# Statistics pass on POOL: the identity addition three graphs ahead, before the power and small products of two graphs ahead

## The chip, the cores and the metric

The kernel runs on all eight cores of one Trainium2 chip, one program for all of them, without communication between the cores. The metric is the device time in microseconds of the slowest core. Everything is float32 on the outside.

## The reference, cut to what matters

The input is 32 graphs of 512 nodes with 256 features each (`x`) and a weighted adjacency matrix 512 x 512 per graph (`adj`). Four layers follow one another, each with a residual: a graph convolution with batch norm, a masked attention with 8 heads, a layer of neighbour sums with an MLP, and a graph attention with 4 heads. Only the first concerns the change:

```python
h = relu(layernorm(x))
A = adj + eye(N)
deg = A.sum(axis=-1)
dis = where(isinf(deg ** -0.5), 0.0, deg ** -0.5)
A_hat = dis[:, :, None] * A * dis[:, None, :]
out = einsum('bmn,bnh->bmh', A_hat, h @ W.T + b)
flat = out.reshape(B * N, H)                  # all 32 graphs
flat = (flat - flat.mean(0)) * rsqrt(flat.var(0) + 1e-5) * bn_weight + bn_bias
x = x + relu(flat) + res_weight * h
```

Mean and variance of the batch norm go over the rows of all 32 graphs, so every core needs statistics of all of them.

## The kernel before, in words

Each core owns 4 of the 32 graphs (at places 0, 8, 16 and 24 of its own order), but works through all 32 in a first, statistics pass: it forms the aggregate A_hat h of each graph, and adds up its Gram matrix, from which mean and variance follow. It stores pre-norm outputs of its own graphs alone. Then a second pass runs the remaining layers on the 4 own graphs, in orders written out by hand. The change does not touch the second pass.

In the statistics pass the nodes of a graph are four tiles of 128 rows. The loop `first_pass` runs on every engine over n = -3 to 33, and on each engine calls a list of parts in a fixed order; a part given with the number `ahead` works on graph n + ahead. So the order of each engine's queue is the order of its list, and semaphores tie the lists together. `ABUF` is 3: adjacency tiles (`c_at`, by turns two halves of `pT` and `p3T`) and x tiles have three buffers; most small columns have two, and all of these columns are parts of the tensor `diag`, as the trace names them.

For one graph, in order of dependence:

- SP, `load_at`, `load_x` (L498, L489): loads adjacency (two transfers of 512 KB) and x (512 KB), three graphs ahead. A buffer is free again when DVE has made the low parts and the pair sums of the graph three before.
- POOL, `add_eye` (L686): adds the identity to the four diagonal blocks in place, 128x512 elements. It signals `c_eye`.
- DVE, `c_stats` (L1035), `pair_sums` (L1082, waits for `c_eye`), `column_sums` (L1089), `c_mean_var` (L1045): statistics of x, and the adjacency added over its four tiles in two steps (128x1024, then 128x512).
- PE, `degree_sum` (L1511): eight small matmuls of the column sums, the degrees. It is the last part of PE's list, two graphs ahead.
- POOL, `spread` (L694, L695): two additions on 128x4 columns, minus the mean and variance plus epsilon.
- DVE, `degrees` (L1054, L1055, L1057), the last but two parts of DVE's list: guards empty rows.
- POOL, `chain`: the power -1/2 of variances and degrees (L663, 128x8), and then small products on 128x4 columns, L710, (L712 for own graphs,) L714, L715, L717. L710, L714 and L717 each wait for the result before them. The last signals `c_chain_ok`.
- ACT, `at_high` (L800): the adjacency rounded to its high part, after `c_eye`; DVE, `at_low` (L1064), twice: the remainder. Both one graph ahead.
- ACT, `norm` (L808): normalises x with the chain's columns, one graph ahead; `hs_high` (L827, L829): the high part of the result; DVE, `hs_low` (L1070, L1072): the remainder.
- PE, `aggregate` (L1526): 48 matmuls of high and low parts; ACT, `take_y` (L840): takes the four results out of PSUM; PE, `add_gram` (L1537).
- POOL, `keep_r` (L722): keeps one column of the results, of the graph before.
- For own graphs: transposes (L1553), a linear layer (L1566, L1109), the residual on DVE (L1098) behind the degrees, and stores.

DVE's list in one round is: c_stats (2 ahead), pair_sums (2), at_low first half (1), column_sums (2), c_mean_var (2), at_low second half (1), hs_low (1), degrees (2), for own graphs the residual (1).

Of the kernel before, what the change touches and what calls it, by code (L numbers as in the profile page):

```python
# [157 lines left out]
def gnn_stack(nc, x, adjT, w0T, b0, b0_col, bn_w, bn_b, res_w, wqT, wkT, wvT, woT, bo, eps, w1, b1, rms_w, w2, b2,  # L158
# [4 lines left out]
    with ctx:  # L163
# [290 lines left out]
        def second_pass(order, steps):  # L454

            assert {token.partition(":")[0] for token in order} <= set(steps)
            for token in order:
                name, _, g = token.partition(":")
                steps[name](int(g))

        def first_pass(eng, parts):

            for n in range(-ABUF, G + 2):
                for ahead, part in parts:
                    if 0 <= n + ahead < G:
                        part(n + ahead)
# [156 lines left out]
        def _(pool):  # L623
# [97 lines left out]
                pool.wait_ge(*y_ok.upto(g, T))  # L721
                nc.gpsimd.tensor_copy(r_all[:, g, :], y_s[:, g % 2, :, D]).then_inc(r_ok.sem, 1)  # L722

            first_pass(pool, [(2, add_eye), (-1, keep_r), (2, spread), (2, chain)])
            pool.wait_ge(bn_steps.sem, BN_VAR)
            power(bn_c[:, 3, :], bn_c[:, 2, :], K).then_inc(bn_pow.sem, 1)
            late_consts()
# [287 lines left out]
        def _(dve):  # L1015
# [264 lines left out]
            def a_max(j, p):  # L1280

                chunk, t = divmod(j, T)
                two_heads = 2 * chunk + p

                def f(g):
                    _, n = a_unit(U_NAT + 2 * j + p)
                    dve.wait_ge(*a_filled[p].upto(g, n + 1))
                    nc.vector.tensor_reduce(minus_max[:, t * H1 + 2 * two_heads:t * H1 + 2 * two_heads + 2], pair[p][:, :, :], AX.X, ALU.max,  # L1288
                                            negate=True).then_inc(a_copied[p].sem, 1)
                return f  # L1290
# [618 lines left out]
```

## Time and profile before

| | |
|---|---|
| median of 3 runs | 951.65 us (951.58 to 955.46) |
| the profiled execution | 953.58 us |
| its slowest core, core 3: span | 951.8 us |
| spans of the eight cores | 941.8 to 951.8 us |
| busy, share of the span | PE 88%, PE weight loads 71%, DVE 67%, ACT 50%, POOL 35% |
| the statistics pass | up to about 362 us |

The profile takes one execution apart on its slowest core. PE stands for TensorE, DVE for VectorE, ACT for ScalarE, POOL for GpSimd, SP for the engine that issues the loads here. A row of a timeline gives the start, the duration, the engine, the line in the kernel, the operation and its tiles; in brackets the idle time before it and what ended it. Spans on POOL are rough.

### The profile page before, as it was taken

What the parts mean: (1) busy time and instruction counts of PE and PEld (TensorE: products, weight loads), DVE (VectorE), ACT (ScalarE), POOL (GpSimd) and SP (SyncE); (2) the same over time, 40 slices, a digit from 0 to 9 for tenths busy, and PEclk for the clock granted to TensorE, in tenths of its full rate; (3) what the DMA queues carried; (4) which work ended last, traced back from release to release, by engine and by line L of the source; (5) the groups of instructions that cost most, each with busy time, mean ns of one, the idle gap of its engine ahead of it and who ended that gap; (6) DMA issues with size and microseconds to landing.
All of it is one profiled execution on the core that took longest, in us unless ns stands there. A gap on an engine that the chain in (4) does not pass through costs nothing.

```text
span 951.8 us, 13769 instructions; the slowest of 8 cores (941.8 to 951.8 us)
## 1 busy us (share of the span) xinstructions
PE 833.6 (88%) x4923; PEld 675.3 (71%) x4923; DVE 640.5 (67%) x1275; ACT 475.5 (50%) x842; POOL 333.7 (35%) x438
## 2 busy tenths in 40 slices
PE   1999999989999999199788859978999899999997
PEld 1989898989998988076356535755677666878867
DVE  3767776777677773648767687887598659645435
ACT  3667767776677664011641447243860476144120
POOL 2434545444544441401511474024630067015010
PEclk9999999999999999599999989998999899999999
DMA  7448854354554431053007010610018000200000
GB/s 215 155 156 257 221 171 160 134 156 155 160 173 155 156 133 45 23 140 61 0 11 190 1 44 1 155 48 20 1 26 197 23 1 1 68 0 1 23 0 23
DMA packets 55427, 87.08 MB, mean 91 GB/s; under 512 B 4896, under 2 KB 26272, under 8 KB 55360
## 3 DMA queue, kind: packets, MB, share of 16 engines
q1 hardware_dynamic: 55360, 86.21, 31.2%
q8 instruction: 39, 0.64, 0.3%
q14 instruction: 28, 0.23, 0.1%
HBM read 67.25 MB, written 6.29 MB: 77 GB/s over the span
## 4 chain that ended last, share of the span: by engine, by line
PE 41%; DVE 20%; issue 16%; POOL 15%; ACT 5%; SPq 1%; DMA 1%; POOLq 0%; DVEq 0%; ACTq 0%
PE bank L1780 6%; POOL diag L663 5%; PE bank L1847 5%; PE pair L1526 4%; PE obank L1706 4%; PE pair L1501 3%; PE bank L1501 3%; DVE minus_max L1288 3%; POOL diag L694 3%; DVE pT L1277 2%; PE bank L1860 2%; PE bank L1736 2%; POOL pT L686 2%; DVE row_buf L1089 2%; PE pair L1692 2%
## 5 line engine op out<-in xcount | busy, mean ns | idle before, releaser
L758 POOL TENSOR_TENSOR pT<-pT,node_edge 128x1024 f32<-128x1024 f32 x32 | 75.1, 2357 | 136.9 <-ACT pT L870 136.8
L1526 PE MATMUL pair<-w_room,k_parts 128*128 128x258 f32 x768 | 108.1, 295 | 13.4 <-issue 13.4
L1526 PE MATMUL pair<-wqkv_s,q_parts 128*128 128x258 f32 x768 | 106.5, 293 | 7.0 <-issue 7.0
L1526 PEld LDWEIGHTS pair<-w_room,k_parts 128*128 128x128 f32 x768 | 99.1, 195 | 15.2 <-issue 15.0
L1526 PEld LDWEIGHTS pair<-wqkv_s,q_parts 128*128 128x128 f32 x768 | 98.2, 194 | 7.5 <-issue 7.5
L870 ACT ACTIVATE pT<-pair 128x1024 f32<-128x1024 f32 x64 | 64.2, 1026 | 67.8 <-PE pair L1692 48.7
L840 ACT ACTIVATE y_s<-pair,diag 128x257 f32<-128x257 f32 x128 | 59.1, 468 | 72.5 <-PE pair L1526 72.4
L1288 DVE TENSOR_REDUCE minus_max<-pair 128x2 f32<-128x1024 f32 x64 | 75.5, 1217 | 17.9 <-PE pair L1667 17.6
L1706 PE MATMUL obank<-pT,v 128*64 128x512 f32 x256 | 66.7, 647 | 23.7 <-DVE pT L1277 18.9
L663 POOL TENSOR_TENSOR diag<-diag,minus_half 128x8 f32<-128x8 f32 x32 | 57.5, 1798 | 75.2 <-DVE diag L1057 75.2
L808 ACT ACTIVATE b_at<-hid,diag 128x256 f32<-128x256 f32 x128 | 66.8, 593 | 31.0 <-POOL diag L717 30.9
L1537 PE MATMUL obank<-y_s 128*128 128x258 f32 x256 | 76.6, 381 | 0.0
L1277 DVE TENSOR_TENSOR pT<-pT,node_edge 128x1024 f32<-128x1024 f32 x32 | 53.9, 1695 | 32.1 <-ACT pT L870 32.0
L694 POOL TENSOR_TENSOR diag<-diag,minus_one 128x4 f32<-128x4 f32 x32 | 33.9, 1061 | 105.6 <-DVE diag L1045 105.6
L1082 DVE TENSOR_TENSOR att1T<-pT 128x1024 f32<-128x1024 f32 x22 | 27.0, 1225 | 55.1 <-POOL pT L686 55.1
L1860 PE MATMUL bank<-sel 128*128 128x512 f32 x210 | 59.8, 418 | 0.0
L1706 PEld LDWEIGHTS obank<-pT,v 128*64 128x64 f32 x256 | 16.9, 143 | 57.9 <-DVE pT L1277 26.8
L1780 PE MATMUL bank<-w_s,hid 128*128 128x256 f32 x256 | 57.9, 383 | 0.0
L1847 PEld LDWEIGHTS bank<-v,p3T 128*128 128x128 f32 x448 | 52.5, 192 | 4.8 <-DVE p3T L1447 3.1
L1537 PEld LDWEIGHTS bank<-y_s 128*128 128x128 f32 x256 | 48.5, 189 | 7.2
L1780 PEld LDWEIGHTS bank<-w_s,hid 128*128 128x128 f32 x256 | 47.8, 190 | 8.1 <-issue 1.7
L1847 PE MATMUL bank<-v,p3T 128*128 128x65 f32 x448 | 52.8, 274 | 0.6 <-DVE p3T L1447 0.6
(234 smaller groups left out, 1758.9 us busy)
## 6 DMA issues: line engine op xcount, KB each, us to landing
pT<-in_adjT SPq DMA_DIRECT2D x44, 512.0 KB, 5.7
hid<-in_x SPq DMA_DIRECT2D x32, 512.0 KB, 7.4
p3T<-in_adjT SPq DMA_DIRECT2D x20, 512.0 KB, 5.6
a_at<-in_adjT SPq DMA_DIRECT2D x8, 512.0 KB, 4.9
b_at<-in_adjT SPq DMA_DIRECT2D x8, 512.0 KB, 5.2
k_parts<-high_parts SPq DMA_DIRECT2D x32, 128.0 KB, 2.5
q_parts<-high_parts SPq DMA_DIRECT2D x32, 128.0 KB, 5.0
x_res<-hid SPq DMA_DIRECT2D x4, 512.0 KB, 6.1
```

The source lines that it names most:

```text
L663: return nc.gpsimd.tensor_tensor(out_ap, in_ap, minus_half[:, 0:n], ALU.pow)
L758: nc.gpsimd.tensor_tensor(half, half, node_edge[:, 0:2, :], ALU.mult).then_inc(a_masked[0].sem, 1)
L808: i = nc.scalar.activation(c_hs[:, t, :], c_x[g % ABUF][:, t, :], ACT.Relu, bias=c_shift[:, g % 2, t:t + 1], scale=c_scale[:, g % 2, t:t + 1])
L870: nc.scalar.activation(dst, pair[p][:, :, :], func, **more).then_inc(a_copied[p].sem, 1)
L1277: nc.vector.tensor_tensor(half, half, node_edge[:, 2:4, :], ALU.mult).then_inc(a_masked[1].sem, 1)
L1288: nc.vector.tensor_reduce(minus_max[:, t * H1 + 2 * two_heads:t * H1 + 2 * two_heads + 2], pair[p][:, :, :], AX.X, ALU.max, negate=True).t ...
L1526: i = nc.tensor.matmul(agg_sum[t], c_parts[g % 2][:, a, k, t * P:(t + 1) * P], c_hs_parts[g % 2][:, b, k, :], start=k == 0 and n == 0, sto ...
L1537: i = nc.tensor.matmul(gram[k], y[:, k * P:(k + 1) * P], y[:, k * P:YC], start=g == 0 and t == 0, stop=g == G - 1 and t == T - 1)
L1706: last = nc.tensor.matmul(obank[2 * DH1 * i:2 * DH1 * (i + 1), :], two_heads[:, DH1 * i:DH1 * (i + 2)], pT[:, i, k, :], start=k == 0, stop ...
L1780: i = nc.tensor.matmul(dst[:, (t % 2) * D:(t % 2 + 1) * D], hid[:, k, t * P:(t + 1) * P], w2_s[:, k, :], start=k == 0, stop=k == KH - 1)
L1847: i = nc.tensor.matmul(dst[:, t * w:(t + 1) * w], probs[:, k, t * P:(t + 1) * P], v3[:, k * H3 + h, :], start=k == 0, stop=k == T - 1)
L1860: nc.tensor.matmul(into, sel3[:, 0, :], sel3[:, :, :].rearrange("p h n -> p (h n)"), start=True, stop=True)
```

## The change

One list on POOL gets another order, and one part of it another lead. Per round, POOL ran: add_eye of graph n+2, keep_r of n-1, spread of n+2, chain of n+2. Now it runs: keep_r of n-1, spread of n+2, add_eye of n+3, chain of n+2. No instruction is added or taken away, and no other engine's list changes.

```diff
-            first_pass(pool, [(2, add_eye), (-1, keep_r), (2, spread), (2, chain)])
+            first_pass(pool, [(-1, keep_r), (2, spread), (3, add_eye), (2, chain)])
```

The moved part is:

```python
def add_eye(g):
    pool.wait_ge(*c_at_in[g % ABUF].upto(g // ABUF, 2))
    d = diagonal(c_at[g % ABUF])
    nc.gpsimd.tensor_tensor(d, d, ident[:, None, :].broadcast_to([P, T, P]), ALU.add).then_inc(c_eye.sem, 1)
```

## Rows read from the trace of the kernel before

**Rows 1.** Stretches: busy us (instructions) per engine, granted clock, DMA share, GB/s.

```profile
234.00:256.00 22.00, 20.87 (x149) 20.33 (x149) 15.89 (x45) 15.20 (x32) 9.92 (x18) 0.92 0.45 144
256.00:276.00 20.00, 18.10 (x140) 17.57 (x140) 14.74 (x39) 14.13 (x30) 9.90 (x18) 1.00 0.50 160
```

**Rows 2.** Waits, 40 to 360 us: waiter <- releaser, us, times, longest.

```profile
DVE att1T L1082 <- POOL pT L686: 52.6, 20, 3.0
```

**Rows 3.** Timeline of POOL: start us, us, engine line op out<-in [idle before].

```profile
227.61 1.65 POOL L663 TENSOR_TENSOR diag<-diag,minus_half 128x8 f32<-128x8 f32 x1 [5.20 <-DVE diag L1057]
229.42 0.20 POOL L710 TENSOR_TENSOR diag<-diag 128x4 f32<-128x4 f32 x1 [0.17 <-POOL diag L663]
229.70 0.20 POOL L714 TENSOR_TENSOR diag<-diag 128x4 f32<-128x4 f32 x1
...
230.00 0.20 POOL L717 TENSOR_TENSOR diag<-diag 128x4 f32<-128x4 f32 x1
230.16 1.28 POOL L686 TENSOR_TENSOR p3T<-p3T,ident 128x512 f32<-128x512 f32 x1
...
234.80 1.08 POOL L694 TENSOR_TENSOR diag<-diag,minus_one 128x4 f32<-128x4 f32 x1 [3.24 <-DVE diag L1045]
...
237.85 1.65 POOL L663 TENSOR_TENSOR diag<-diag,minus_half 128x8 f32<-128x8 f32 x1 [1.81 <-DVE diag L1057]
```

**Rows 4.** Timeline of DVE over the same period.

```profile
227.45 1.40 DVE L1035 BATCH_NORM_STATS2 diag<-hid 128x6 f32<-128x256 f32 x4
231.47 1.23 DVE L1082 TENSOR_TENSOR att1T<-p3T 128x1024 f32<-128x1024 f32 x1 [2.62 <-POOL p3T L686]
232.61 1.22 DVE L1064 TENSOR_TENSOR k_parts<-pT,k_parts 128x1024 fp32r<-128x1024 f32 x1
233.74 0.69 DVE L1089 TENSOR_TENSOR row_buf<-att1T 128x512 f32<-128x512 f32 x1
234.35 0.37 DVE L1045 BATCH_NORM_AGGREGATE diag<-diag 128x2 f32<-128x6 f32 x4
234.63 1.20 DVE L1064 TENSOR_TENSOR k_parts<-pT,k_parts 128x1024 fp32r<-128x1024 f32 x1
235.74 0.16 DVE L1070 TENSOR_TENSOR w_room<-diag,w_room 128x4 fp32r<-128x4 f32 x1
```

**Rows 5.** Timeline of ACT over the same period: norm and high parts.

```profile
230.24 2.09 ACT L808 ACTIVATE b_at<-hid,diag 128x256 f32<-128x256 f32 x4 [1.03 <-POOL diag L717]
...
232.69 1.71 ACT L829 ACTIVATE w_room<-b_at,diag 128x256 fp32r<-128x256 f32 x4
```

**Rows 6.** Timeline of PE over the same period.

```profile
227.00 3.15 PE L1526 MATMUL pair<-wqkv_s,q_parts 128*128 128x258 f32 x24
...
235.52 0.95 PE L1511 MATMUL bank<-ones,row_buf 128*128 128x1 f32 x8
237.60 2.66 PE L1526 MATMUL pair<-w_room,k_parts 128*128 128x258 f32 x14 [1.13 <-issue]
```

**Rows 7.** Timelines of POOL and DVE where two operations meet.

```profile
202.74 2.63 POOL L663 TENSOR_TENSOR diag<-diag,minus_half 128x8 f32<-128x8 f32 x1 [1.81 <-DVE diag L1057]
...
202.58 1.28 DVE L1098 SCALAR_TENSOR_TENSOR hid<-a_xr,resw_s,hid 128x1024 f32<-128x1024 f32 x1
...
578.72 2.37 POOL L742 TENSOR_TENSOR x_mid<-x_mid,b_s 128x1024 f32<-128x1024 f32 x1
...
579.03 2.61 DVE L1303 TENSOR_TENSOR att1T<-att1T,rden 128x512 f32<-128x512 f32 x1
```

**Rows 8.** Loads of the adjacency: time to landing, all 64, and one issue.

```profile
DMA to landing us min/median/max: 3.6/5.7/13.3
...
235.86 0.88 SPq L498 DMA_DIRECT2D pT<-in_adjT  x2
```

**Rows 9.** Timeline of POOL: first and last L694 of 30 after start-up.

```profile
36.92 1.09 POOL L694 TENSOR_TENSOR diag<-diag,minus_one 128x4 f32<-128x4 f32 x1 [3.37 <-DVE diag L1045]
...
352.80 1.08 POOL L694 TENSOR_TENSOR diag<-diag,minus_one 128x4 f32<-128x4 f32 x1 [3.24 <-DVE diag L1045]
```

## The prediction

> **What bounds the kernel now.** I read the stretches first. The change touches only the statistics pass, which ends at about 362 us of a span of 951.8; what follows is not edited and can only shift. In a steady stretch TensorE (PE) is 91% busy at the full granted clock of 1.00, VectorE (DVE) 74%, and GpSimd (POOL) 50% (18.10, 14.74 and 9.90 of 20 us) [rows 1]. So PE is close to the limit, but it isn't the limit: its rows show 9.47 us of work for one graph (227.00 to the end of the degree matmuls at 236.47), and then 1.13 us of idle time [rows 6].
>
> The view of waits says where the rest goes. DVE's pair sums (L1082) wait for the identity addition (L686) 20 times for 52.6 us in one pair of buffers alone, 2.6 us each time [rows 2]. The timelines of one period show why [rows 3, 4]. I measure a period from one start of the degree power (L663) to the next: 227.61 to 237.85, 10.24 us. It is a closed ring. The power and the small products end at 230.20; the identity addition stands behind them in POOL's queue, 230.16 to 231.44; the pair sums start at 231.47; DVE then works without a gap until the next degrees release the next power at 237.85. In numbers: 2.59 for the chain on POOL, 1.28 for the addition, 6.4 for DVE.
>
> A second ring runs beside it, through ScalarE (ACT) [rows 5]: the chain's last product ends at 230.20, norm runs from 230.24, the high parts are ready at 234.40, DVE's low parts start 0.07 later at the earliest, and from their start to the next power are 2.11 us (235.74 to 237.85). So from the end of the chain to the next power are 0.04 + 4.16 + 0.07 + 2.11 = 6.38 us, with 2.59 for the chain 8.97 us: 1.27 shorter than the ring that rules today. PE is the third candidate, at about 9.5 us.
>
> **The periods.** From the first to the last start of L694 (mean part of the spread) after start-up are 315.88 us and 29 periods [rows 9]. By their starts, 20 of them take 10.24 us; 3 take 11.24, since DVE's residual (L1098) of an own graph stands ahead; 2 take 11.19, one of them the stretch in which the granted clock is 0.92 [rows 1]; 4 take 13.6 to 14.0, in which the own graph's linear layer fills PE. The last six are PE's: a shorter ring elsewhere doesn't shorten them.
>
> **The change, part by part.** Removed: the addition (1.28 us) between POOL's chain and the pair sums. Moved: one L686 per graph, with its wait for the load of its tile. It now stands behind spread and ahead of the chain, and one graph further ahead. It issues no DMA. keep_r and spread move one place up, at no cost: keep_r's copy waits for an output of the graph before, which is ready already (it starts at once behind the addition).
>
> Its new place: L694 of spread ends at 235.88, L695 takes 0.2 more, and POOL is idle until the power at 237.85 [rows 3]: 1.8 us are free for 1.28. If ACT's part has become late (below) there is more room still, since DVE then waits. The new wait is that for the load: the chain is queued behind it, and norm on ACT waits for the chain. The load is issued at 235.86 when DVE has taken the low parts, and lands 5.7 us later by the median (13.3 the longest, in start-up) [rows 8]. It is wanted behind the spread one period later, at about 246.1, so the landing may take 10 us and 4.5 are slack. I cost it at nothing; what a landing takes beyond 10 us, the chain would take whole.
>
> **What the freed pair sums run into.** This is the decisive step. POOL's small additions take 0.20 us alone, but the L694 that meets DVE's low parts (L1064, 234.63 to 235.83) takes 1.08, from 234.80 to 235.88: it comes through when the DVE instruction ends [rows 3, 4]. The power, too: 2.63 instead of 1.65 us when it starts 0.16 behind the residual (202.58) [rows 3, 7]. And it goes the other way: an elementwise product of DVE (L1303), started inside POOL's 2.37 us addition L742, takes 2.61 and ends 0.55 us after POOL's [rows 7]. So a POOL operation and a DVE operation with two SBUF inputs exclude each other. The Trainium skill says the same (SBUF — State Buffer, Who interferes with whom): a VectorE instruction with two SBUF inputs contends with a GpSimd instruction that reads SBUF, and the one that issues first holds the port for its whole length. By that rule the change isn't the pure gain that the removed wait suggests; the trace agrees, by the rows just named.
>
> Today the addition's place protects the chain: while the chain runs, DVE does its c_stats (one input; the power beside it keeps its 1.65) and then waits for POOL. After the change the pair sums start at once behind c_stats, and three DVE instructions with two SBUF inputs pass the chain: pair sums, low parts, column sums. By start to start they take 231.47 to 232.61, 1.14; 1.13; and 0.61 [rows 4]. The chain's products each wait for the one before by a semaphore (229.42 to 229.70 is 0.28 for one), so DVE has its next instruction going before POOL's next product asks. Worked out for the same period:
> - pair sums free at the end of c_stats, 228.80 (c_stats starts at 227.45 and takes 1.40, less the usual overlap). If the power holds the port up to its end they start at 229.26; if only while it reads its 8 elements, at 228.80. They end at 230.40 or 229.94, and the product L710 (asking since 229.42) comes through.
> - low parts, 1.13: to 231.53 or 231.07; then L714.
> - column sums, 0.61: to 232.14 or 231.68; then L715 and L717, 0.35 together: the chain ends at 232.50 or 232.05 instead of 230.20.
>
> So the chain takes 4.89 or 4.44 us instead of 2.59, and with the 6.38 behind it the second ring takes 11.27 or 10.82 us. It becomes the bound, 1.03 or 0.58 us above today's 10.24. DVE's own work does not grow, it only changes where it waits (for ACT's high parts, not for POOL). PE idles about 1.6 instead of 1.1 us per period or less. Which end? Nearest to "held" is L742, which kept DVE out to its end; nearest to "not held" is the short L694: it came through at 235.8, and DVE's L1070 still started at 235.74, with no gap behind the low parts [rows 3, 4]. The power is long as the one and reads as little as the other, so I take the middle, 0.80. By the Trainium skill's rule of the whole length (same page and section) it would be the upper end.
>
> **The sum.** 20 ordinary periods and 3 with the residual (its 1.0 us stands ahead of the power in both kernels) gain 0.80 each: 23 x 0.80 = 18.4 us; the six of PE at most 0.1 us each, 0.3 together. Against the profiled execution (953.58 us, span 951.8) this is 972.3; against the median of the runs shown, which is 1.9 lower, 951.65 + 18.7 = 970.4. The bounds: 23 x 0.58 = 13.3 gives 965.0, 23 x 1.03 + 0.4 = 24.1 gives 975.8.
>
> **The rivals.**
> 1. PE becomes the bound (faster). If the chain meets DVE without loss, the second ring takes 8.97 and PE's 9.5 rules: 20 x 0.74 = 14.8 less, the three with the residual 1.2 less each: -18.4, 933. For it: all of the wait does go. Against it: the collisions L694 and L1098, which appear whenever two such operations meet.
> 2. POOL gets through in one go: only the pair sums delay the chain, to an end near 231.2 (L710 at 230.40, then 0.28, 0.30 and 0.20). The ring takes 3.57 + 6.38 = 9.95, and the time falls by 23 x 0.29 = 6.7 to 945, or by less, up to no change. Against it: 0.28 between products, and DVE with no gap between its own.
> 3. The clock (much slower). PE's idle time grows, and after one such idle time the granted clock of a 22 us stretch was 0.92 [rows 1], 1.8 us of PE time. One such loss in each period makes 9.47 + 1.8 = 11.3, which the new ring still covers. But if one period in five ran at the lower level of 1.2 instead of 2.4 GHz, its 9.3 us of matmuls would last twice as long, 18.6 instead of 11: 4 or 5 x 7.5 us on top of the forecast, 1000 to 1008.
> 4. The load is late: the addition waits for its tile with the chain behind it. It decides from a landing time of 10 us, against 5.7 at the median [rows 8]. 1 us late in ten periods: +10 on top, 980.
>
> **How the numbers follow.** Forecast 0.70; rival 1 0.11; rival 2 0.08; rival 3 0.05; rival 4 0.06. Predicted is the forecast's own 970.4. The range takes its bounds, a margin of 8 us below (an overlap between chain and DVE that I count as lost), and rival 4 above: 957 to 983. It leaves out rivals 1 to 3, some 0.2 with what they share. A measurement of this kernel can tell some 0.5%, 4.8 us, from no change. Faster by more: rival 1 and half of rival 2, 0.15; within: 0.06; slower: 0.79.
>
> **What would show it.** In the trace after: L1082 no longer waits for L686; the products L710, L714 or L715 are up to 1.1 us long or the chain L663 to L717 takes 4.4 to 4.9; ordinary periods are 10.8 to 11.3; DVE waits for ACT (L829) ahead of L1070; PE idles 1.5 or more per graph. It would be wrong if the products keep their 0.20 (then rival 1), if L715 and L717 get through with L714 (then nearer to rival 2), or if L686 shows a wait for a DMA in the steady periods (rival 4).

## The result and the profile after

The changed kernel takes 968.39 us (median of 4 runs, 965.90 to 973.45), against 952.46 us for the kernel before in the same comparison (4 runs, 951.58 to 955.46). The ratio is 1.0161, with a 95% interval of 1.0128 to 1.0194: slower by 1.6%. Some executions of any of these kernels run in a slower state, with a lower clock on the cores of one die; the medians and ratios here and below leave them out. The profiled execution took 966.23 us, its slowest core is core 0 with a span of 964.4 us, and the spans of the cores go from 957.0 to 964.4. Stated against the execution profiled before, the span has grown by 12.6 us, from 951.8.

All rows of this section are of the changed kernel, on core 0, unless another is named. Two periods between 252 and 273 us, in the view of stretches (columns as in [rows 1]):

```profile
251.90:273.10 21.20, 18.93 (x145) 18.37 (x145) 15.21 (x41) 14.46 (x31) 13.37 (x18) 1.00 0.46 148
```

The work per graph of PE and DVE is about the same as in [rows 1]; POOL is busy 6.7 us per graph instead of about 5.0, with the same nine instructions. The view of waits from 40 to 370 us, largest first:

```profile
...
ACT b_at L808 <- POOL diag L717: 55.7, 24, 4.0
DVE w_room L1070 <- ACT w_room L829: 37.4, 12, 4.4
...
DVE wqkv_s L1070 <- ACT wqkv_s L829: 34.1, 12, 4.3
```

No L1082 appears in it. In the kernel before it waited in both tensors of the adjacency, for the 52.6 us of [rows 2] and for

```profile
DVE att1T L1082 <- POOL p3T L686: 23.4, 9, 2.7
```

together 76.0 us in 29 periods, and all of that is gone. DVE waits for ACT's high parts instead, in both of the buffers that these take by turns, 71.5 us in 24 periods. The timelines of one ordinary period, the first behind those of an own graph as the one of [rows 3] is, show who made ACT late. POOL:

```profile
241.47 1.65 POOL L663 TENSOR_TENSOR diag<-diag,minus_half 128x8 f32<-128x8 f32 x1 [6.25 <-DVE diag L1057]
243.29 0.60 POOL L710 TENSOR_TENSOR diag<-diag 128x4 f32<-128x4 f32 x1 [0.17 <-POOL diag L663]
243.97 1.06 POOL L714 TENSOR_TENSOR diag<-diag 128x4 f32<-128x4 f32 x1
244.98 0.65 POOL L715 TENSOR_TENSOR diag<-diag,h_shift 128x4 f32<-128x4 f32 x1
245.58 0.20 POOL L717 TENSOR_TENSOR diag<-diag 128x4 f32<-128x4 f32 x1
...
247.15 1.28 POOL L686 TENSOR_TENSOR pT<-pT,ident 128x512 f32<-128x512 f32 x1
252.07 1.65 POOL L663 TENSOR_TENSOR diag<-diag,minus_half 128x8 f32<-128x8 f32 x1 [3.64 <-DVE diag L1057]
```

DVE beside it:

```profile
241.31 1.39 DVE L1035 BATCH_NORM_STATS2 diag<-hid 128x6 f32<-128x256 f32 x4
242.62 1.21 DVE L1082 TENSOR_TENSOR att1T<-p3T 128x1024 f32<-128x1024 f32 x1
243.75 1.22 DVE L1064 TENSOR_TENSOR k_parts<-pT,k_parts 128x1024 fp32r<-128x1024 f32 x1
244.88 0.68 DVE L1089 TENSOR_TENSOR row_buf<-att1T 128x512 f32<-128x512 f32 x1
...
249.98 0.17 DVE L1070 TENSOR_TENSOR w_room<-diag,w_room 128x4 fp32r<-128x4 f32 x1 [3.00 <-ACT w_room L829]
```

L710 ends (243.89) just after the pair sums (243.83), L714 (245.03) just after the low parts (244.97), L715 (245.63) just after the column sums (245.56). Three products that took 0.20 us in [rows 3] take 0.60, 1.06 and 0.65. The chain takes 241.47 to 245.78, 4.31 us instead of 2.59, and the period 10.60 instead of 10.24. ACT and PE in the same period:

```profile
245.81 2.08 ACT L808 ACTIVATE b_at<-hid,diag 128x256 f32<-128x256 f32 x4 [2.75 <-POOL diag L717]
```

```profile
251.83 3.15 PE L1526 MATMUL pair<-w_room,k_parts 128*128 128x258 f32 x24 [1.52 <-issue]
262.43 3.13 PE L1526 MATMUL pair<-wqkv_s,q_parts 128*128 128x258 f32 x24 [1.13 <-issue]
```

ACT starts norm 0.03 us behind the chain, as before, but has waited 2.75 us for it instead of 1.03 [rows 5]. PE idles 1.52 us instead of the 1.13 of [rows 6]. Both are the first period behind an own graph; in the periods that follow PE idles 1.13 us, and in the kernel before it idled 0.76 to 0.81 in most of them, as in this row of its core 3:

```profile
269.26 3.15 PE L1526 MATMUL pair<-wqkv_s,q_parts 128*128 128x258 f32 x24 [0.76 <-issue]
```

So PE's idle time per graph grows by about as much as the period, 0.36 us.

The start-up shows the same thing more strongly. Core 3, the second chain of the kernel before, POOL:

```profile
28.82 2.63 POOL L663 TENSOR_TENSOR diag<-diag,minus_half 128x8 f32<-128x8 f32 x1 [4.08 <-DVE diag L1057]
...
32.11 0.20 POOL L717 TENSOR_TENSOR diag<-diag 128x4 f32<-128x4 f32 x1
```

and of the changed kernel on the same core, POOL and then DVE:

```profile
31.20 2.63 POOL L663 TENSOR_TENSOR diag<-diag,minus_half 128x8 f32<-128x8 f32 x1 [8.50 <-DVE diag L1057]
33.91 3.04 POOL L710 TENSOR_TENSOR diag<-diag 128x4 f32<-128x4 f32 x1
...
37.18 1.18 POOL L715 TENSOR_TENSOR diag<-diag,h_shift 128x4 f32<-128x4 f32 x1
38.31 0.19 POOL L717 TENSOR_TENSOR diag<-diag 128x4 f32<-128x4 f32 x1
```

```profile
33.95 1.21 DVE L1082 TENSOR_TENSOR att1T<-p3T 128x1024 f32<-128x1024 f32 x1
35.08 1.22 DVE L1064 TENSOR_TENSOR k_parts<-pT,k_parts 128x1024 fp32r<-128x1024 f32 x1
36.21 0.68 DVE L1089 TENSOR_TENSOR row_buf<-att1T 128x512 f32<-128x512 f32 x1
```

This chain takes 7.30 us (31.20 to 38.50) instead of 3.49. The chain before it took 5.55 instead of 2.53 on this core.

To see where the time went I took the starts of all 32 powers (L663) from the timelines of all eight cores, and the median over the cores of three parts: up to the start of the fourth power, the 28 periods from there to the last power, and the rest of the span. The last column is the period that occurs most often.

| us | start-up | 28 periods | rest | ordinary period |
|---|---|---|---|---|
| before | 52.8 | 302.3 | 592.6 | 10.25 |
| after | 59.6 | 311.1 | 589.6 | 10.60 |
| difference | +6.8 | +8.8 | -3.0 | +0.35 |

The three differences add up to 12.6 us. In the rest the cores of one execution differ by more than these 3 us (588.2 to 596.0 before, 588.0 to 591.4 after), so I don't read it as an effect of the change.

### The profile page after: what moved, and what is told of

It is laid out like the page before. It is cut to its first block, busy times and chain, and to the rows that moved or that the text cites. A ratio compares the mean times of both kernels' runs of the same rounds, so it can differ in the third digit from the quotient of the medians.

```text
span 964.4 us, 13769 instructions; the slowest of 8 cores (957.0 to 964.4 us)
## 1 busy us (share of the span) xinstructions
PE 840.7 (87%) x4923; PEld 685.8 (71%) x4923; DVE 640.6 (66%) x1275; ACT 472.7 (49%) x842; POOL 380.9 (39%) x438
## 3 DMA queue, kind: packets, MB, share of 16 engines
HBM read 67.25 MB, written 6.29 MB: 76 GB/s over the span
## 4 chain that ended last, share of the span: by engine, by line
PE 51%; DVE 16%; issue 14%; POOL 10%; ACT 6%; SPq 1%; DMA 1%; POOLq 0%; DVEq 0%; ACTq 0%
PE pair L1526 11%; PE bank L1780 6%; PE bank L1847 4%; PE obank L1706 3%; PE pair L1501 3%; PE obank L1537 3%; PE bank L1501 3%; DVE minus_max L1288 3%; POOL diag L663 3%; PE bank L1736 2%; DVE pT L1277 2%; PE bank L1860 2%; PE pair L1692 2%; PE bank L1511 2%; PE bank L1537 1%
## 5 line engine op out<-in xcount | busy, mean ns | idle before, releaser
L1526 PE MATMUL pair<-w_room,k_parts 128*128 128x258 f32 x768 | 112.2, 302 | 14.2 <-issue 14.2
L1526 PE MATMUL pair<-wqkv_s,q_parts 128*128 128x258 f32 x768 | 112.4, 304 | 10.5 <-issue 10.5
L1526 PEld LDWEIGHTS pair<-w_room,k_parts 128*128 128x128 f32 x768 | 103.0, 203 | 15.2 <-issue 15.0
L1526 PEld LDWEIGHTS pair<-wqkv_s,q_parts 128*128 128x128 f32 x768 | 104.0, 206 | 11.0 <-issue 11.0
L663 POOL TENSOR_TENSOR diag<-diag,minus_half 128x8 f32<-128x8 f32 x32 | 54.6, 1707 | 135.7 <-DVE diag L1057 135.7
L1277 DVE TENSOR_TENSOR pT<-pT,node_edge 128x1024 f32<-128x1024 f32 x32 | 50.9, 1604 | 32.8 <-ACT pT L870 32.7
L1860 PE MATMUL bank<-sel 128*128 128x512 f32 x210 | 57.7, 406 | 0.0
L1035 DVE BATCH_NORM_STATS2 diag<-hid 128x6 f32<-128x256 f32 x128 | 44.6, 411 | 9.8 <-DMA hid<-in_x 9.8
```

The source lines that it names most:

```text
L663: return nc.gpsimd.tensor_tensor(out_ap, in_ap, minus_half[:, 0:n], ALU.pow)
L1277: nc.vector.tensor_tensor(half, half, node_edge[:, 2:4, :], ALU.mult).then_inc(a_masked[1].sem, 1)
L1526: i = nc.tensor.matmul(agg_sum[t], c_parts[g % 2][:, a, k, t * P:(t + 1) * P], c_hs_parts[g % 2][:, b, k, :], start=k == 0 and n == 0, sto ...
L1860: nc.tensor.matmul(into, sel3[:, 0, :], sel3[:, :, :].rearrange("p h n -> p (h n)"), start=True, stop=True)
```

## The experiments

All kernels but the one before are the changed kernel with the edit shown, in part shortened. The question was whether the loss is the port collision of DVE's pair sums with POOL's chain, or something else: a smaller lead of DVE, the addition's new place, PE's clock. One comparison table first; ratios are against the kernel before in the same comparison (its medians there are 952.5 to 954.9 us), so small differences are read from the ratios; the other columns are those of the table above.

| kernel | median us (runs) | ratio, 95% interval | start-up | 28 periods | ordinary |
|---|---|---|---|---|---|
| after | 968.39 (4) | 1.0161, 1.0128 to 1.0194 | 59.6 | 311.1 | 10.60 |
| guard | 947.87 (9) | 0.9935, 0.9910 to 0.9960 | 52.6 | 296.1 | 10.13 |
| reduce | 944.94 (8) | 0.9913, 0.9881 to 0.9944 | 52.6 | 292.7 | 10.01 |
| swap | 976.15 (3) | 1.0227, 1.0189 to 1.0265 | 59.2 | 315.7 | 10.71 |
| hybrid | 965.30 (4) | 1.0120, 1.0076 to 1.0163 | 52.8 | 314.2 | 10.60 |
| split | 957.83 (11) | 1.0037, 1.0018 to 1.0056 | 52.6 | 308.1 | 10.44 or 10.60 |
| split_res | 958.17 (12) | 1.0041, 1.0024 to 1.0059 | 51.7 | 307.8 | 10.44 or 10.60 |
| split_mean | 929.66 (5) | 0.9750, 0.9725 to 0.9774 | 52.2 | 278.6 | 9.31 to 9.36 |

### guard: the pair sums wait for the chain

```diff
 def pair_sums(g):
     dve.wait_ge(*c_eye.upto(g, 1))
     if g > 0:
         dve.wait_ge(*c_col_ok.upto(g, 0))
+        dve.wait_ge(*c_chain_ok.upto(g - 1, 1))
```

> The changed kernel, with one wait more: DVE's pair sums of graph g (L1082) wait until POOL's chain of graph g-1 is through. Theory A (the port): in the changed kernel the power and small products take 4.31 us from the start of L663 to the end of L717 instead of 2.59, only because three two-input operations of DVE pass them. Held back, the chain takes 2.6 us again, without the identity addition in the ring; the ring through ACT is 2.6 + 6.3 = 8.9 us, PE's 9.5 us per graph become the bound, ordinary periods are 9.5 to 9.7, and the time is 930 to 940 us, 1.5 to 2.2% below the kernel before. Rival B (what the change costs is the order on POOL itself, or later work on ACT and PE, not the port): a wait more on DVE can't help, periods stay at 10.6 or more and the time at 966 to 975.

Measured: 947.87 us, 0.9935. A wait was added, and the kernel takes 2.1% less time than the changed one (947.87 / 968.39), and less than the kernel before. On core 4 the chain is short again, POOL:

```profile
262.90 1.65 POOL L663 TENSOR_TENSOR diag<-diag,minus_half 128x8 f32<-128x8 f32 x1 [1.42 <-DVE diag L1057]
...
265.31 0.20 POOL L717 TENSOR_TENSOR diag<-diag 128x4 f32<-128x4 f32 x1
```

So the pair sums' early start is what made the chain long. But the gain is smaller than expected: the time is not 930 to 940 and the period not 9.5 to 9.7 us, but 10.13. The missing part is a second collision. The addition of the same kernel, one period earlier, and DVE's remainder of norm (hs_low) at that moment:

```profile
260.03 1.45 POOL L686 TENSOR_TENSOR pT<-pT,ident 128x512 f32<-128x512 f32 x1
```

```profile
259.86 2.70 DVE L1072 SCALAR_TENSOR_TENSOR wqkv_s<-b_at,diag,wqkv_s 128x256 fp32r<-128x256 f32 x4
```

The four instructions of L1072 take 2.70 us, with the addition between them; in the kernel after, where the addition runs while DVE waits, they take 1.66. The degrees and the next power stand behind them, so that 1.04 us goes into the period: 3.04 us from the start of L1072 to the next power (259.86 to 262.90) instead of 2.00 (250.07 to 252.07 in the changed kernel). With the 7.09 from the power to the next L1072 (262.90 to 269.99) the period is 10.13; without the collision it would be 9.09, less than PE's work.

### reduce: the pair sums with one input, without a wait

```diff
-nc.vector.tensor_tensor(c_pair_sum, at[:, 0:K], at[:, K:T], ALU.add)
+nc.vector.tensor_reduce(c_pair_sum, at.rearrange("p (a k) n -> p k n a", a=2), AX.X, ALU.add)
```

> The changed kernel, with DVE's pair sums computed by a reduction over pairs (one SBUF input, 2048 elements per partition read) instead of an addition of two inputs. DVE does more: L1082 should take 2.2 to 2.4 us instead of 1.21. No wait is added. Theory A (the port): the reduction doesn't keep POOL out, and it covers the whole chain, so L710, L714 and L715 are back at 0.20 us, the chain at 2.6, ordinary periods at 9.5 to 9.7, and the time at 930 to 942 us. Rival B (not the port): DVE's list is 1.0 to 1.2 us longer and nothing is gained, periods of 10.6 or more, 966 us or slower.

Measured: 944.94 us, 0.9913, a little more than the 930 to 942 expected. DVE's pair sums take 2.33 us instead of 1.21 and start as early as in the changed kernel, yet nothing of the chain is held up. Core 2, POOL and then DVE:

```profile
261.63 1.65 POOL L663 TENSOR_TENSOR diag<-diag,minus_half 128x8 f32<-128x8 f32 x1 [1.95 <-DVE diag L1057]
...
264.02 0.20 POOL L717 TENSOR_TENSOR diag<-diag 128x4 f32<-128x4 f32 x1
...
268.41 1.27 POOL L686 TENSOR_TENSOR pT<-pT,ident 128x512 f32<-128x512 f32 x1
```

```profile
262.78 2.33 DVE L1082 TENSOR_REDUCE att1T<-pT 128x1024 f32<-128x2048 f32 x1
...
268.43 1.28 DVE L1070 TENSOR_TENSOR w_room<-diag,w_room 128x4 fp32r<-128x4 f32 x1 [0.19 <-ACT w_room L829]
```

Guard alone could be read as a matter of DVE's order in time. This run excludes that: no wait, more work on DVE, and still 2.4% less time than the changed kernel (944.94 / 968.39). What matters is the second SBUF input. The second collision is here too, from the other side: L1070, started 0.02 us behind the addition, takes 1.28 instead of 0.16. The period is the chain's 2.59, the 6.29 from there to the next power in the changed kernel, and these 1.12: 10.00, measured 10.01.

### swap: mean and variance ahead of the column sums

```diff
-(1, at_low 0), (2, column_sums), (2, c_mean_var), (1, at_low 1)
+(1, at_low 0), (2, c_mean_var), (2, column_sums), (1, at_low 1)
```

> The changed kernel, with the order of two parts on DVE exchanged: c_mean_var (one input, L1045) ahead of column_sums (two inputs, L1089). The same instructions and waits. Theory A (the port): the column sums no longer pass the chain between L714 and L715, the chain is 0.4 to 0.6 us shorter (3.7 to 3.9 instead of 4.31), ordinary periods 10.0 to 10.2 instead of 10.60, the time 955 to 962 us. Rival B (not the port): no difference to the changed kernel, 966 to 970.

Measured: 976.15 us, 1.0227. Slower, not faster: a miss. Core 3, POOL:

```profile
268.00 0.19 POOL L715 TENSOR_TENSOR diag<-diag,h_shift 128x4 f32<-128x4 f32 x1
268.15 0.76 POOL L717 TENSOR_TENSOR diag<-diag 128x4 f32<-128x4 f32 x1
```

DVE's L1045 (one input) gives POOL a gap of 0.29 us, 267.91 to 268.20. L715 passes in it, but L717 waits for L715's result and asks at 268.15; the column sums start at 268.20 and end at 268.85, and L717 ends at 268.91, just behind them. The chain takes 4.42 us, 0.11 more than in the changed kernel, and the ordinary period 10.71, 0.11 more. One gap for one product is worth nothing while another product stands behind it. 19 such periods make 2.1 of the 4.6 us that the 28 periods have grown by; the rest goes with a lower granted clock (last section): of the 152 periods of the eight cores outside those of own graphs 46 have a mean clock below 0.90, against 16 in the changed kernel.

### hybrid: the old order on POOL for the first rounds

```diff
-first_pass(pool, [(-1, keep_r), (2, spread), (3, add_eye), (2, chain)])
+# n < 2: (2, add_eye), (-1, keep_r), (2, spread), (2, chain)
+# n = 2: add_eye of n+2 first, then as below
+# n > 2: (-1, keep_r), (2, spread), (3, add_eye), (2, chain)
```

> The changed kernel, with the order of the kernel before on POOL in the rounds up to the second graph (n below 2), and the new order from there. It asks how much of the loss lies in start-up: in the changed kernel the powers of graphs 1 to 3 come later and the fourth power of the slowest cores starts some 8 us later than before (62.0 instead of 53.6 us on core 3), in part with one product L710 of 3.04 us. Theory S (the order causes this, as the chain meets DVE's operations there too): the fourth power starts at 53 to 56 us, ordinary periods stay 10.60, the time is 959 to 964 us. Rival L (the loads of the first microseconds, which differ between executions, cause it): 966 to 970 us and a start-up as in the changed kernel.

Measured: 965.30 us, 1.0120, slightly above the 959 to 964 expected. The start-up is back at 52.8 us, so those 6.8 us come from the order of the first rounds and from nothing that is loaded or set up there. But only about 3 of them arrive at the end: the 28 periods grow from 311.1 to 314.2. The first period in the new order takes 11.62 us on core 0, 1.0 more than an ordinary one. The other 2 us go with the granted clock: of the 152 periods of the eight cores outside those of own graphs 29 have a mean clock below 0.90, against 16 in the changed kernel, and take about 11.2 us instead of 10.60. Of the 24 sets of three periods around an own graph 14 take 36.8 us or more instead of 35.7, against 7. Why the clock is lower more often here isn't shown. The intervals of this kernel and the changed one overlap.

### split and split_res: pair sums beside the power

```diff
 def c_stats(g):                       # one of four bn_stats
-    for t in range(T): bn_stats(t)
+    bn_stats(0)
+def c_stats_rest(g): bn_stats(1), bn_stats(2), bn_stats(3)
-[(2, c_stats), (2, pair_sums), (1, at_low 0), ...
+[(2, c_stats), (2, pair_sums), (2, c_stats_rest), (1, at_low 0), ...
```

split_res also moves the residual of own graphs to behind c_stats_rest.

> The changed kernel, with DVE's c_stats cut in two: the first of its four bn_stats, then the pair sums, then the other three. The same instructions, no wait added. It follows from two readings: in the changed kernel the power (L663) keeps its 1.65 us though the pair sums run beside its second half, so a power seems to need the port only at its start; and the small products need 0.9 us without a two-input operation of DVE. Here the pair sums (1.13) fall beside the power and the three bn_stats (1.0) beside the products. Theory A (port, and the power needs it only at its start): L663 1.65, L710 to L717 0.20 each, chain 2.6 us, ordinary periods at PE's bound of 9.5 to 9.7, since DVE's list is 7.7 us plus at most 1.3 for the addition; time 932 to 941 us. Rival (the power needs the port at its end too, or DVE's pair sums are held until it ends): L663 above 1.65 or L1082 above 1.25, chain 3.0 to 3.7, periods 10 to 10.3, time 945 to 955.

> As the kernel with c_stats cut in two, and besides the residual of an own graph (L1098, two inputs, 1.28 us) is moved on DVE from behind the degrees to behind the three bn_stats of the next round, so that it doesn't meet the power. Where the residual stood ahead of the power, the power took 2.63 or DVE waited for ACT's own_norm with the chain behind. Expected: the period with the residual falls from 11.1 to 10.1 or less, 3 times in the pass, so 2 to 4 us less than the kernel with c_stats cut alone: 929 to 938 us. Rival: the later store and load of x (L489 waits for the residual) costs it back; then no difference between the two, and a c_stats that waits for its load.

Measured: 957.83 and 958.17 us, 1.0037 and 1.0041, where 932 to 941 and 929 to 938 had been expected: a miss. The start-up is back at 52.6 us, but the 28 periods lose only 3.0 of the 8.8 us that the change had added. Five lines are added to the kernel, so that pair sums, low parts and degrees are L1087, L1069 and L1062 here. Split, core 1, DVE and then POOL:

```profile
261.05 1.21 DVE L1087 TENSOR_TENSOR att1T<-p3T 128x1024 f32<-128x1024 f32 x1
262.18 1.07 DVE L1040 BATCH_NORM_STATS2 diag<-hid 128x6 f32<-128x256 f32 x3
263.17 1.21 DVE L1069 TENSOR_TENSOR q_parts<-pT,q_parts 128x1024 fp32r<-128x1024 f32 x1
```

```profile
260.88 1.65 POOL L663 TENSOR_TENSOR diag<-diag,minus_half 128x8 f32<-128x8 f32 x1 [3.49 <-DVE diag L1062]
262.70 0.20 POOL L710 TENSOR_TENSOR diag<-diag 128x4 f32<-128x4 f32 x1 [0.17 <-POOL diag L663]
262.98 0.20 POOL L714 TENSOR_TENSOR diag<-diag 128x4 f32<-128x4 f32 x1
263.13 1.30 POOL L715 TENSOR_TENSOR diag<-diag,h_shift 128x4 f32<-128x4 f32 x1
264.39 0.65 POOL L717 TENSOR_TENSOR diag<-diag 128x4 f32<-128x4 f32 x1
```

The rows show two things. The pair sums start 0.17 us behind the power and take 1.21 us, the power 1.65: neither is held up, though both lie on top of each other for the whole of the pair sums. And two products pass during the one-input statistics, but the third, started 0.04 us ahead of the low parts (263.13 and 263.17), ends only with them: it takes 1.30, and the fourth, beside the column sums, 0.65. The chain is 4.16 us long (260.88 to 265.04). With the 6.29 behind it that is 10.45, and the periods are 10.44 or 10.60. Moving the residual changed nothing that can be measured. That is the time that its rival gave, but not for the rival's reason: no wait of the statistics for a load appears between 40 and 370 us. The period with the residual takes 10.88 instead of 10.96 us, where 1.0 us less had been expected.

### guard_small_eye and after_small_eye: the addition without its size

```diff
-tensor_tensor(diagonal(c_at), diagonal(c_at), ident, ALU.add)      # 128x512
+tensor_tensor(c_at[:, 0, 0:T], c_at[:, 0, 0:T], ident[:, 0:T], ALU.add)   # 128x4
```

> The kernel in which the pair sums wait for the chain, with the identity addition (L686, 128x512) replaced by an addition on 128x4: the identity is left out. It asks what keeps that kernel at periods of 10.13 us though its chain is back at 2.6. Theory C (a second collision): with the chain in time, DVE's low parts of the scaled rows (L1070, L1072) fall beside the addition, which takes the port for 1.3 us (L1072 2.70 instead of 1.67 for four); without it periods fall to PE's bound, 9.5 to 9.7. Rival (the wait itself, or DVE's list, is the limit): periods stay at 10.1.

> The changed kernel, with the identity addition (L686, 128x512) replaced by an addition on 128x4: the identity is left out. In the changed kernel the addition runs while DVE waits for ACT, so theory A expects nothing of it there: chain 4.31, ordinary periods 10.60 as in the changed kernel. Rival (the addition's new place costs something by itself): shorter periods, by up to 1.3 us.

These kernels add only four of the identity's columns, so they leave it out and compute something else. Measured: 927.20 us and 966.53 us, one run each. With the guard, the addition costs some 20 us (947.87 - 927.20; 296.1 against 276.7 us in the 28 periods): the ordinary period falls from 10.13 to 9.32 or 9.47, PE's work. In the changed kernel it costs nothing: the period stays 10.60. So the changed kernel is bound by the chain and what follows it, and the guarded one by the second collision.

### split_mean and split_mean_small_eye: room for the whole chain

The power takes care of itself beside the pair sums; what the chain needs is 0.8 us behind it (229.42 to 230.20 in [rows 3]) in which DVE has one input. In split the one-input statistics last only 0.47 us from the start of L710 (262.70) to that of the low parts (263.17). L1045 (0.37, one input) can stand there too, and its result releases spread and the next addition earlier. The edit is shown against split:

```diff
-[(2, c_stats), (2, pair_sums), (2, c_stats_rest), (1, at_low 0), (2, column_sums), (2, c_mean_var), ...
+[(2, c_stats), (2, pair_sums), (2, c_stats_rest), (2, c_mean_var), (1, at_low 0), (2, column_sums), ...
```

> As the kernel with c_stats cut in two, and c_mean_var (one input) moved on DVE ahead of the first low parts. In the kernel with c_stats cut, L715 asked for the port 0.04 us after DVE's low parts had begun (263.13 against 263.17) and took 1.30 us, and L717 then met the column sums. c_mean_var's 0.28 us in between should let both through. Theory A: L710 to L717 0.20 each, chain 2.6 us, ordinary periods between PE's bound of 9.4 (seen with the identity left out) and 9.8, the time 932 to 942 us, faster than both kernels. Rival (the identity addition L686, which must now fall beside two-input operations of DVE's list, or waits for its load, gives it back): chain 2.6 but periods of 10.0 or more, 944 us or slower.

> The same kernel with the identity addition replaced by one on 128x4: the identity is left out. It gives the floor of this order. Theory A: periods of 9.3 to 9.5 and 925 to 930 us, as when the pair sums waited for the chain and the identity was left out. If the kernel with the whole addition has the same periods, the addition is hidden there; the difference per period is what it costs.

Measured: 929.66 us, 0.9750 (0.9725 to 0.9774), a little less than the 932 to 942 expected, and 927.31 us for the one run with the small addition. Split_mean leaves nothing of the computation out, and beats both kernels. Core 0, POOL in a period of an own graph, which has one product more, and DVE:

```profile
261.15 1.65 POOL L663 TENSOR_TENSOR diag<-diag,minus_half 128x8 f32<-128x8 f32 x1 [2.52 <-DVE diag L1062]
...
263.57 0.20 POOL L717 TENSOR_TENSOR diag<-diag 128x4 f32<-128x4 f32 x1
...
265.66 2.27 POOL L686 TENSOR_TENSOR p3T<-p3T,ident 128x512 f32<-128x512 f32 x1
```

```profile
261.33 1.21 DVE L1087 TENSOR_TENSOR att1T<-pT 128x1024 f32<-128x1024 f32 x1
262.45 1.07 DVE L1040 BATCH_NORM_STATS2 diag<-hid 128x6 f32<-128x256 f32 x3
263.56 0.38 DVE L1050 BATCH_NORM_AGGREGATE diag<-diag 128x2 f32<-128x6 f32 x4
263.85 1.19 DVE L1069 TENSOR_TENSOR q_parts<-pT,q_parts 128x1024 fp32r<-128x1024 f32 x1
```

The chain ends at 263.77, before the low parts start at 263.85. The addition starts 2.1 us behind the chain's last product, earlier than in guard, and meets DVE's second low parts (2.27 us instead of 1.28); it is over at 267.93. It costs nothing that shows, as the run with the small addition says: both have ordinary periods of 9.31 to 9.36. The view of waits of split_mean on core 0 has PE as what DVE waits for ahead of the degrees, in 28 periods:

```profile
DVE diag L1059 <- PE bank L1516: 14.4, 28, 1.2
```

PE is the bound now: it idles only 3.7 us between 100 and 325 us.

## Why the prediction was right, and where its steps missed

The forecast was 970.4, slower by 18.7; measured were 968.39, and +15.9 against the runs of the kernel before beside it. Mechanism and sign are those of the text, and the time lies in its range. That it lies within 2 us of the forecast is luck: the periods were to give all of the 18.7 us and gave 8.8, and the start-up, which the sum left out, gave another 6.8. By the 8.8 us alone the time would be 951.65 + 8.8 = 960.5, below the forecast's own lower bound of 965.0.

- **The waits of L1082 go, and DVE waits for ACT instead.** Right: no such wait is left, and L1070 waits for L829 in 24 periods.
- **DVE's three two-input instructions pass the chain.** Right, in the order given: pair sums, low parts, column sums each let one product through. Guard and reduce show the cause by two edits that have only the collision in common.
- **The size per period.** This is the step that missed, a mis-sized term: +0.36 us instead of 0.80, below even the lower bound of 0.58. The text took the middle between a power that holds the port to its end and one that doesn't. It doesn't: the pair sums start 1.15 us behind it and run beside it, and split shows the same at 0.17 us. That leaves 0.58. Another 0.13 was counted twice: L715 ends with the column sums, and only L717 comes behind them, so the chain is 4.31 and not 4.44. The way from its end to the next power is 6.29 instead of 6.38, 0.09. 0.58 - 0.13 - 0.09 = 0.36.
- **The sum over the pass.** The text let 23 periods grow by 0.80. On core 3 the 19 periods outside the own graphs grew by 5.8 us together: 15 of them from 10.24 to 10.60, the first not at all (10.60), and two in either kernel are at the lower clock (11.2). The three sets of three periods around an own graph went from 35.1 or 35.2 us to 36.8, 35.7 and 35.7, 2.8 us together. The second set shows how: 10.27, 11.25 and 13.62 became 11.85, 10.50 and 13.37. The set of 36.8 has a period at a mean clock of 0.85 (11.73). Together 8.6 us on this core, where 18.7 had been forecast.
- **The start-up.** Missed: periods were counted only from behind it, and it cost 6.8 us. The chains of its first three graphs grew by 3.0, 3.8 and 1.7 us on core 3, and one product was held for 3.04 us, where the text had let each product lose to one DVE instruction. Hybrid shows that these 6.8 us belong to the order of the first rounds.
- **The signs.** Of those that the text names, L1082 without a wait, products of up to 1.1 us and the wait for L829 appear; a chain of 4.4 us, periods of 10.8 and 1.5 us of idle time of PE per graph do not: 4.31, 10.60 and 1.13.
- **The addition's new place and its load.** Right: after_small_eye shows that the place costs nothing. What the text didn't see is that this holds only because DVE waits there; once the chain is short, the same place costs 20 us (guard against guard_small_eye).
- **The first rival, PE as the bound (933).** It did not happen. But split_mean comes near that case: where the chain meets no collision in ordinary periods the time is 929.66, near the 933 worked out for it, though its list on DVE has another order.
- **The load as rival.** Only in start-up did the addition wait for its load, once, 5.8 us on core 0, and in the kernel before it did so too (6.1 us on core 3).

## What to carry to other kernels

A wait between DVE and POOL may be what keeps their two-input instructions apart; before it is removed, list what both engines run in the freed time and give the short dependent instructions on POOL a stretch of one-input work on DVE beside them, as long as all of them together. Each of them that falls outside loses to one DVE instruction, as a rule, so a stretch for two of the four took only 3.0 of the 8.8 us off the periods (split) and one for all brought the period down to PE's own work (split_mean, 0.9750). Count the rounds of start-up on their own: here they made 6.8 of the 12.6 us.

## What the runs showed of the hardware

- **A long POOL instruction with few elements leaves the port free.** The power (128x8, 1.65 us) and the pair sums (128x1024 with two SBUF inputs, 1.21 us) lay on top of each other in split, and neither was longer than alone. The addition of 128x512 did exclude DVE: 1.28 us in which L1070 (0.16 alone) took 1.28. The Trainium skill (SBUF — State Buffer, SBUF: two separate sides) says that whichever of the two starts first gets the shared pair of ports "for the whole instruction". The rows of the power differ from that, and the measurement decides; those of the addition agree. Two small products differ too: L715 in split (263.13) and L710 in the start-up (33.91) started 0.04 us ahead of a DVE instruction by the profile, whose spans on POOL are rough, and yet ended with it or later. In the other direction the power that started 0.16 us behind the residual took 2.63 [rows 7], so it does wait for one that already runs.
- **Who comes next isn't fixed.** In ordinary periods a product that asks while a DVE instruction runs comes through at that one's end, although DVE has its next one ready. In start-up L710 started at 33.91 with DVE's pair sums 0.04 behind it, and ended at 36.95, with the end of the column sums (36.89) and not of the first or second DVE instruction. Why it lost three times is open; no run was made for it.
- **PE's clock.** Periods of 11.2 us lie between those of 10.6. The view of stretches of the changed kernel, two neighbouring periods:

```profile
262.67:273.27 10.60, 9.46 (x74) 9.18 (x74) 7.60 (x21) 7.23 (x16) 6.68 (x9) 1.00 0.44 144
273.27:284.48 11.21, 11.21 (x77) 10.92 (x77) 7.69 (x21) 7.72 (x16) 6.67 (x10) 0.85 0.50 172
```

and PE's first matmuls of the second one:

```profile
273.03 4.47 PE L1526 MATMUL pair<-w_room,k_parts 128*128 128x258 f32 x24 [1.14 <-issue]
```

These 24 matmuls take 4.47 us instead of the 3.15 of [rows 6], behind an idle time of PE, and the period is 0.6 us longer. PE has been at work again for about 1 us at the full clock (273.03 to 274.00) when it falls; from 275.00 to 277.00 the granted clock is 0.50, the lower of its two levels, and from 278.00 it is 1.00 again. The idle times of 1.52 and 1.13 us shown further up were followed by the full clock. From 100 to 350 us (to 325 for split_mean, whose pass is shorter) the mean granted clock and PE's idle time are 0.99 and 16.5 us in the kernel before (core 3), 0.96 and 20.0 in the changed one (core 0), and 1.00 and 3.7 in split_mean (core 0); swap (core 0) has 0.93 and 20.2. More idle time of PE and a lower clock go together in the first three, but swap shows that the sum of it doesn't fix the clock, and no run was made for this alone. It is the third rival in a small form.
